# A four-layer decoder on one core: the first layer and the later ones in one block, with the fractal dimension beside them

## The diff under test

The three blocks become one, with no clearing and no barrier in it. Each lane takes layer 0 as "aabbabab": a is attention and retention of its next batch, b the butterfly MLP of its next batch; then it goes on with layers 1 to 3. A fifth program on each engine makes the butterfly weights, then the fractal dimension from the eight rows of batch 0 (a layer norm of those rows stands for the scaling to 0..1, which no comparison with the mean depends on), then circ, then the lifting of the later weights by a matmul with an identity whose row 0 is changed. x is worked on in x_all itself. The eps of a norm is added by a third group of statistics, so that GpSimd has one step per norm. The MLP mixture of layer 3 computes the hidden parts of four experts, then their four outputs, then adds those. ctx is transposed at the start of each batch, by TensorE and ScalarE. The ORDER strings are new for all engines.

```diff
-ORDER_FIRST = {
+ORDER = {
...
-ORDER_OTHERS = {
...
-        x = lane_sb("x", [SEQ, DIM])
...
-        stats = lane_sb("stats", [SEQ, 6])
+        stats = lane_sb("stats", [SEQ, 9])
...
             def mlp_hidden(self, u, e):
 
-                self.wait(gate_taken[u] if e == 0 else y_taken[u])
+                self.wait(gate_taken[u] if e == 0 else y_taken[u] if e == FOUR else h_ready[u])
...
-            def mlp_out(self, u, e):
+            def mlp_out(self, u, part):
                 self.wait(h_ready[u])
-                for c in range(4):
-                    a = (e * 4 + c) * 128
-                    last = nc.tensor.matmul(own[u][:, 0:128], plane(hidden[u], c), field("L3_ffn_W2")[:, a:a + 128],
-                                            start=(c == 0), stop=(c == 3))
+                for i in range(FOUR):
+                    for c in range(4):
+                        a = ((part * FOUR + i) * 4 + c) * 128
+                        last = nc.tensor.matmul(plane(own[u], i), plane(pT[u], i * 4 + c), field("L3_ffn_W2")[:, a:a + 128],
+                                                start=(c == 0), stop=(c == 3))
                 last.then_inc(y_psum[u], 1)
...
+            def later_weights(self):
+                self.pe.wait_ge(ctx_loaded, 16)
+                self.pe.wait_ge(later_in, 32)
+                self.pe.wait_ge(vector_side, 10)
+
+            def context(self, u, i):
+                self.pe.wait_ge(x_done[u], ROUNDS + i)
+                nc.tensor.transpose(own[u][:, 0:128], ctx_all[:, batch_columns(u, i)], ident).then_inc(attT_psum[u], 1)
                 yield
...
+            def batch(self, u, i):
+                self.x[u] = x_all[:, batch_columns(u, i)]
...
-                nc.vector.tensor_tensor(x[u][:, :], x[u][:, :], own[u][:, 0:128], ALU.add).then_inc(x_done[u], 1)
+                nc.vector.tensor_tensor(self.x[u], self.x[u], own[u][:, 0:128], ALU.add).then_inc(x_done[u], 1)
...
             def norm(self, u):
 
                 self.wait(var_ready[u])
-                nc.gpsimd.tensor_scalar(rs[u][:, 0:1], mv[u][:, 1:2], EPS_LN, None, ALU.add).then_inc(rstd_ready[u], 1)
-                self.wait(rstd_ready[u])
-                nc.gpsimd.tensor_tensor(rs[u][:, 1:2], rs[u][:, 0:1], minus_half[:, :], ALU.pow).then_inc(rstd_ready[u], 1)
+                nc.gpsimd.tensor_tensor(rs[u][:, 1:2], mv[u][:, 1:2], minus_half[:, :], ALU.pow).then_inc(rstd_ready[u], 1)
...
+        FIRST_STEPS = "aabbabab"
 
         def first_layer(s, u):
+            attended, through = iter(range(ROUNDS)), iter(range(ROUNDS))
+            for step in FIRST_STEPS:
+                if step == "a":
+                    yield from s.start(u, next(attended))
+                    yield from s.rope_attention(u)
+                    yield from s.retention(u)
+                else:
+                    s.batch(u, next(through))
+                    yield from s.butterfly_mlp(u)
+
+        def all_layers(s, u):
+            yield from first_layer(s, u)
+            settle(s.seen, u)
+            s.later_weights()
             for i in range(ROUNDS):
-                yield from s.start(u)
-                yield from s.rope_attention(u)
-                yield from s.retention(u)
-                yield from s.butterfly_mlp(u)
-                yield from s.ends(u, i * LANES + u)
...
+                yield from layers_1_to_3(s, u, i)
...
+                    sp.wait_ge(prep_taken, NS)
+                    sp.wait_ge(rel_loaded, 16)
+                    sp.wait_ge(vector_side, 10)
+                    sp.dma_start(pack["later"][:, :], dram["later"]).then_inc(later_in, 16)
+                    yield
+                    sp.wait_ge(later_in, 16)
+                    sp.wait_ge(scalar_side, 2 + len(pieces))
+                    sp.dma_start(pack["later"][0:1, 0:n_lifted], dram["lifted"]).then_inc(later_in, 16)
+                    yield
...
+                    pe.wait_ge(pool_side, 3)
+                    for i, (at, n) in enumerate(pieces):
+                        pe.wait_ge(later_in, 16)
+                        t.take_core(scalar_side, 3 + i)
+                        for c in range(0, n, 512):
+                            m = min(512, n - c)
+                            last = nc.tensor.matmul(core[:, c:c + m], lift[:, :], pack["later"][:, at + c:at + c + m],
+                                                    start=True, stop=True)
+                        last.then_inc(tensor_side, 1)
+                        yield
...
+                def fractal():
+                    dve.wait_ge(x_done[0], 1)
+                    head = x_all[0:HEAD_ROWS, 0:DIM]
+                    yield from v.after(nc.vector.bn_stats(head_stats, head))
+                    nc.vector.bn_aggr(head_mv, head_stats).then_inc(vector_side, 1)
...
+                    dve.wait_ge(tensor_side, 5)
+                    nc.vector.tensor_copy(circ[:, :], core[:, 0:128]).then_inc(vector_side, 1)
```

More of the change, by code:

```diff
@@ L294, in bias_rows @@
             return bias_bf[:, a:a + n]
-        def end_of_turn():
-            nums = [s.num for s in sems]
-            nc.gpsimd.sem_clear(range(min(nums), max(nums) + 1))
-            nc.all_engine_barrier()
         def over_heads(t, n=HEADS):
@@ L353, in chained, with settle @@
             return link
+        def settle(seen, u):
+            per_round = [(spread_clear, 1), (x_done, 1), (retained, 1), (var_ready, 3), (rstd_ready, 4), (xn_ready, 3),
+                         (psum_for_act, 6), (act_for_pe, 4), (dve_for_pe, 3), (psum_for_dve, 6), (proj_psum, 1),
+                         (k_ready, 1), (v_ready, 1), (expanded, 1), (shifted_psum, 1), (probs_ready, 2), (att_ready, 1),
+                         (h_psum, 1), (h_ready, 1), (kernel_ready, 1)]
+            for s, n in per_round:
+                seen.count[s[u].num] = ROUNDS * n
+            loads = 2 * STAGES0
+            for i, s in enumerate(coef_in):
+                if s in (bd_out[u], bd_out_late[u]):
+                    seen.count[s.num] = 16 * len(range(i, loads, COEF_SLOTS))
+            seen.count[bd_ready[u].num] = 16
+            seen.count[bd_back[u].num] = 1 if u == 0 else 0
         def batch_columns(u, i):
@@ L847, in mlp_mixture, with start @@
                 yield self.router(u, "L3_ffn_W_router")
-                for e in range(EXPERTS):
-                    yield self.mlp_hidden(u, e)
-                    yield self.mlp_out(u, e)
+                for part in range(2):
+                    for e in range(part * FOUR, part * FOUR + FOUR):
+                        yield self.mlp_hidden(u, e)
+                    yield self.mlp_out(u, part)
                 yield self.gate_transpose(u)
                 yield self.gate_bias(u, "L3_ffn_b2")
-            def start(self, u):
+            def batch(self, u, i):
+                pass
+            def start(self, u, i, rounds_done=0):
+                return
                 yield
-            def ends(self, u, b):
-                return
+            def later_weights(self):
[5 more added lines that the diff above has]
+                nc.tensor.transpose(own[u][:, 0:128], ctx_all[:, batch_columns(u, i)], ident).then_inc(attT_psum[u], 1)
                 yield
@@ L880, in norm_stats @@
             def norm_stats(self, u, one=False):
-                yield from self.after(nc.vector.bn_stats(stats[u][:, :], x[u][:, :]))
+                yield from self.after(nc.vector.bn_stats(stats[u][:, 0:6], self.x[u]))
                 nc.vector.bn_aggr(mv[u][:, :], stats[u][:, :]).then_inc(var_ready[u], 1)
@@ L885, in norm_stats, with later_weights, context, batch @@
                 yield
-                self.wait(rstd_ready[u], 2)
+                self.wait(rstd_ready[u])
                 at = slice(1 if one else 0, DIM)
-                nc.vector.tensor_scalar(xn[u][:, at], x[u][:, at], mv[u][:, 0:1], rs[u][:, 1:2], ALU.subtract, ALU.mult)\
+                nc.vector.tensor_scalar(xn[u][:, at], self.x[u][:, at], mv[u][:, 0:1], rs[u][:, 1:2], ALU.subtract, ALU.mult)\
                     .then_inc(xn_ready[u], 1)
                 yield
-            def start(self, u):
+            def later_weights(self):
+                self.dve.wait_ge(later_in, 16)
+            def context(self, u, i):
+                return
+                yield
+            def batch(self, u, i):
+                self.x[u] = x_all[:, batch_columns(u, i)]
+            def start(self, u, i, rounds_done=0):
+                self.batch(u, i)
+                if rounds_done:
+                    self.dve.wait_ge(x_done[u], rounds_done)
                 nc.vector.memset(value_slots(u)[:, :, :, HDIM:HDIM + 1], 1.0)
@@ L1039, in add_linear_experts, with mlp_out @@
                 self.wait(y_taken[u])
-            def mlp_out(self, u, e):
+            def mlp_out(self, u, part):
                 self.wait(y_psum[u])
-                self.add_expert(u, own[u][:, 0:128], e).then_inc(y_taken[u], 1)
+                for i in range(FOUR):
```

(182 more changed lines are left out.)

516 lines of the change are left out of this document (162 added, 354 removed).

## The computation

```python
# layer 0: rope attention, retention on ctx, butterfly MLP
# layer 1: wave filter + Golay code, masked cross-attention on ctx, mixture of 8 linear experts
# layer 2: relative attention, ReLU attention on ctx, mixture of 8 linear experts after an attention
# layer 3: geodesic attention, single-head attention on ctx, mixture of 8 MLPs (128 -> 512 -> 128)

# the filter of layer 1 hangs on one number taken from x after layer 0:
def _fractal_dimension(x):
    s = x.reshape(-1)
    sn = (s - s.min()) / (s.max() - s.min() + 1e-10)
    for sc in (2, 4, 8, 16, 32):
        blk = sn[:sc * sc]                      # the first 1024 values: 8 rows of batch 0
        counts.append(jnp.maximum(jnp.sum(blk > blk.mean()).astype(jnp.float32), 1.0))
    # slope of log(counts) over log(scales), clipped to 1..2
# real * exp(1j * phase) of that number and of the frequency scales the Fourier transform of x

def butterfly(y, weights, dim):                 # 9 stages of 2 x 2 products, up and down
    ...
```

## Where the time went without the edit

| | |
|---|---|
| time, median of 3 runs | 1633.69 us (1631.11 to 1636.87) |
| the profiled execution | 1633.41 us, span 1631.6 us |
| TensorE matmul busy | 1273.6 us, 78% of the span |
| VectorE busy | 992.6 us, 61% |
| ScalarE busy | 833.2 us, 51% |
| GpSimd busy | 347.8 us, 21% |
| chain that ended last | TensorE 46%, ScalarE 15%, VectorE 13% |

### Profiler output for the unedited kernel

The page is one execution under the profiler, slowest core; times in us unless marked ns, Lnnn a source line. Parts: engine busy times, 40 slices in busy tenths (PEclk is TensorE's granted clock), DMA queues, the critical chain, the costliest instruction groups (busy, mean ns, idle before and its releaser), DMA issues.

```text
span 1631.6 us, 30882 instructions
## 1 busy us (share of the span) xinstructions
PE 1273.6 (78%) x12244; PEld 921.0 (56%) x12244; DVE 992.6 (61%) x3020; ACT 833.2 (51%) x1555; POOL 347.8 (21%) x674
## 2 busy tenths in 40 slices
PE   2788885687777789887786999776797888867778
PEld 1455553355554577655554777544575675545568
DVE  7856564455567556565576655656665646676642
ACT  0355654235337863343659544337656543477572
POOL 4133332312112221120212211112122112112110
PEclk9999996598798789997787999887797999977988
DMA  8140001006500000232300003330200050220000
GB/s 284 53 183 1 2 1 61 1 1 139 115 7 1 1 3 3 67 73 60 65 2 1 3 3 67 67 65 20 46 1 4 1 122 13 66 65 2 1 4 4
DMA packets 75578, 68.50 MB, mean 42 GB/s; under 512 B 3485, under 2 KB 71205, under 8 KB 74921
## 3 DMA queue, kind: packets, MB, share of 16 engines
q1 hardware_dynamic: 74426, 64.07, 15.7%
q10 hardware_dynamic: 1008, 2.46, 0.4%
HBM read 40.27 MB, written 26.21 MB: 41 GB/s over the span
## 4 chain that ended last, share of the span: by engine, by line
PE 46%; ACT 15%; DVE 13%; issue 3%; DMA 2%; POOL 1%; SPq 0%; DVEq 0%; POOLq 0%
PE own L691 6%; PE own L699 6%; PE own L562 4%; DVE nmax L917 4%; PE core L543 4%; PE core L510 4%; ACT sx L1294 3%; PE own L683 3%; PE core L489 2%; PE core L523 2%; ACT L1486 1%; PE own L446 1%; DVE pT L931 1%; ACT sx L1364 1%; ACT sx L1365 1%
## 5 line engine op out<-in xcount | busy, mean ns | idle before, releaser
L1294 ACT ACTIVATE sx<-core 128x1024 f32<-128x1024 f32 x160 | 157.1, 1023 | 167.6 <-PE core L543 124.4
L1028 DVE SCALAR_TENSOR_TENSOR x<-own,gate,x 128x128 f32<-128x128 f32 x384 | 130.9, 347 | 141.8 <-PE own L699 108.0
L1523 POOL TENSOR_SCALAR rs<-mv 128x1 f32<-128x1 f32 x192 | 46.2, 241 | 656.5 <-DVE mv L882 656.3
L699 PE MATMUL own<-later,pT 128*128 128x128 f32 x1024 | 150.7, 296 | 28.0 <-ACT pT L1329 27.4
L917 DVE TENSOR_REDUCE nmax<-core 128x16 f32<-128x2048 f32 x64 | 146.4, 2287 | 39.5 <-PE core L510 39.0
L699 PEld LDWEIGHTS own<-later,pT 128*128 128x128 f32 x1024 | 134.5, 205 | 46.9 <-ACT pT L1329 41.0
L562 PE MATMUL own<-sx,v 128*32 128x128 f32 x3072 | 130.7, 302 | 38.6 <-ACT sx L1294 36.2
L691 PE MATMUL own<-xnT,later 128*128 128x128 f32 x1024 | 150.0, 295 | 7.2 <-DVE x L1028 6.7
L691 PEld LDWEIGHTS own<-xnT,later 128*128 128x128 f32 x1024 | 133.2, 204 | 26.2 <-DVE x L1028 14.8
L1532 POOL TENSOR_TENSOR kX<-qk,first 128x512 f32<-128x512 f32 x80 | 84.4, 1056 | 233.2 <-ACT qk L1257 122.4
L510 PE MATMUL core<-kX,qk 32*128 32x256 f32 x1280 | 103.4, 441 | 37.7 <-issue 15.7
(11 more groups left out here) (292 smaller groups left out, 2587.1 us busy)
## 6 DMA issues: line engine op xcount, KB each, us to landing
sx<-shift SPq DMA_DIRECT2D x64, 256.0 KB, 4.8
shift<-sx SPq DMA_DIRECT2D x32, 384.0 KB, 4.9
shift<-pT SPq DMA_DIRECT2D x32, 384.0 KB, 5.0
later<-in_butterfly SPq DMA_DIRECT2D x18, 512.0 KB, 6.7
later<-in_later SPq DMA_DIRECT2D x1, 7207.5 KB
pT<-in_later ACTq DMA_DIRECT2D x2, 1024.0 KB, 5.3
first<-in_first SPq DMA_DIRECT2D x1, 1066.5 KB
out<-x_all SPq DMA_DIRECT2D x16, 64.0 KB, 1.5
```

Source lines behind the costliest of these rows:

```text
L699: last = nc.tensor.matmul(own[u][:, 0:128], plane(hidden[u], c), field("L3_ffn_W2")[:, a:a + 128], start=(c == 0), stop=(c == 3))
L1028: return nc.vector.scalar_tensor_tensor(out=x[u][:, :], in0=y, scalar=gate[u][:, e:e + 1], in1=x[u][:, :], op0=ALU.mult, op1=ALU.add)
L1294: nc.scalar.activation(halves_of(sx[u])[:, half], halves_of(core)[:, half], ACT.Exp, scale=HSCALE)\
```

## Expected

The prediction took the kernel as bound mostly by TensorE in its steady stretch, but not at the seam, and summed 1634 - 48 + 8 - 10 - 8 - 9 - 3 = 1564 us, in 8 of 10 cases between 1530 and 1592 us.

## Timing with the edit

Faster: a run takes 3.7% less time than it did.

The changed kernel takes 1571.86 us (1569.93 to 1573.40, 4 runs) against 1632.4 us in the runs of before beside it: a ratio of 0.963, 95% interval 0.9594 to 0.9666, 61 us less. The profiled execution took 1572.45 us, with a span of 1570.7 us. Three blocks with two barriers are now one block.

The account below looks back on a forecast made before the run.

Parts of the forecast that it names:

- The seam: Between layer 0 and layers 1 to 3: 48 us and 10 us saved, less 8 us of added TensorE work.
- the gap: Between layer 0 and layers 1 to 3: the 48 us from 252 to 300 us were counted as gone.
- the half clock: From 260 to 320 us: without the pause, some 20 us of TensorE work runs at full clock, saving 10 us.
- new TensorE work: Near the end of layer 0: ten matmuls of up to 512 columns come to TensorE, costing some 8 us.
- the 250 us of the forecast: End of layer 0: the reload of the later weights (7.2 MB) should be in before then.
- The start: From 60 to 100 us: two attentions fill TensorE while butterfly weights are made; only 8 us saved, as VectorE is full.
- The norm: In each of 192 norms: a GpSimd step of 241 ns goes; a fifth of 46 us shows, 9 us saved.
- The grouped MLP: In the MLP mixture: its 300 us of matmuls stay and only hand-overs are saved, 3 us.

## Afterwards

### Why the prediction was right, and where two of its terms were not

**The main cause.** The change took 61 us off (ratio 0.963), and most of it is the seam between layer 0 and layers 1 to 3. The kernel before had 33 us there between the last matmul of layer 0 and the first with circ, and a TensorE at half its clock (0.50, the 1.2 GHz level) until some 20 us after. Three things removed that, each with its own number. The first is read from a trace, the others from runs:
- The work in the middle was cut or done elsewhere, and lost its barriers: with the chain for the fractal dimension left in the middle in its new form, and layer 0 not overlapped, the gap is 14 us instead of 33. That is 19 us; how much of it is the barriers was not tried.
- The chain was moved beside other batches: with layer 0 not overlapped, holding it back until layer 0 was done cost 11.5 us (1610.46 against 1598.93 us); its own length there was 10.3 us.
- The lanes cross the seam at different times: forcing all of layer 0 ahead of all of layers 1 to 3, with everything else as changed, cost 24 us (12 to 36). The drain brought the low clock back (0.56 to 0.70 from 270 to 320 us, while the changed kernel is granted 1.00 there). TensorE was busy for 36.5 of these 50 us; with each 10 us of the trace taken at its own granted clock that is 22 us of work at the full clock, so by this estimate some 14 of the 24 us are the clock's.

Together 55 us, less 9 us for the lift matmuls that are now TensorE's: 46 of the 61 us.

**The seam: right.** The forecast had 48 us for the gap and 10 us for the half clock, less 8 us of new TensorE work, 50 us in all. The runs give 46. The reason was right as well: the side chain and the 7.2 MB of weights stay hidden. The load is issued at 183.8 us, and the lift matmuls run from 235.6 to 248.2 us beside layer 0. The DMA queues are quiet again from 202 us, well before the 250 us of the forecast. What came late is the lift, which stands further back in TensorE's order: the lifted row is sent at 249.3 us, the first matmul with circ comes at 255.8 us, and layer 0 ends only at 285.7 us.

**The start: 8 us forecast, none found.** Attention of two batches was to fill TensorE while the butterfly weights are made. It did in part: 63 us of matmuls in the first 100 us instead of 53 (547 records instead of 485). But the granted clock over these 100 us was 0.85 instead of 0.93, and 0.50 from 80 to 95 us, so by busy time times clock the lead is 4 us and not 10 (an estimate). And VectorE makes both the weights and its part of attention. It was the full engine already (10.00 of 10 us from 60 to 70 us before, though only 11.7 of 20 from 80 to 100 us), and with twice the attention in its queue the last copy of the weights for the MLP started at 90.9 instead of 80.5 us. With all of layer 0 forced ahead and the 8.7 us of lift matmuls taken off, layer 0 ends at 273 us instead of 270. The prediction named the full VectorE and still counted 8 us. That this is the reason is argued from the traces: the new order of layer 0 was not run without the other work that now runs beside it.

**The norm: right, 9 us forecast, 8 measured.** Putting the second GpSimd step back cost 8 us, and taking it out of the kernel before, alone, saved 8 us (5 to 11). It is a sixth of the 46 us that 192 steps of 241 ns add up to, where the forecast took a fifth.

**The grouped MLP: 3 us forecast, its worth not measured.** The prediction held that the MLP keeps its 300 us of matmuls and saves hand-overs only. The busy time of the output matmuls fell from 150.7 to 125.3 us, which looks like a miss, but little of it is shown to be time won. In the kernel before, a group of four mostly had the next step right behind it: behind 104 of 113 groups the next matmul starts before the last one of the group has ended, so most of these ends cost nothing. Counted only until the next matmul starts, the output matmuls took 135.7 us before and 120.9 after. Within a group the starts of records at the full clock are 112 ns apart in both kernels; what differs is the clock: 162 of the 1024 records were over 330 ns long before, and 56 are now. TensorE's idle time ahead of the MLP's two kinds of matmuls fell from 35.2 (28.0 and 7.2) to 27.5 us (4.3 and 23.2), which are the hand-overs. The grouping alone in the kernel before, in orders laid out for single experts, took 64 us more and says nothing of its worth; the changed kernel was not run without it.

One run does show what a real stop costs. With TensorE made to wait for its own result after every four output matmuls, the changed kernel took 17 us more (8 to 27 by the two intervals) and these matmuls 148.6 us. There are 32 bursts with 3 such stops each, and (148.6 - 125.3) / 96 is 0.24 us a stop, in which there are also more records at the low clock (130 of 1024 instead of 56); at the full clock the next record starts 332 ns after the last one instead of 112. The Trainium skill, "TensorE: Matmul & The Clock Gate", section "Step-by-step: what each phase is for", says that a single isolated matmul "can't hide its drain" while in a stream the drain of one overlaps the filling of the next. This kernel agrees in kind. The section "Single matmul latency" of the same page of the Trainium skill puts the constant part for a bf16 matmul at about 166 ns at the full clock; the 0.22 to 0.24 us measured here, on fp32 and with the semaphore in them, are more.

**What stays open.** From the first matmul with circ to the end the kernel before needed 1329 us, and the changed kernel with layer 0 forced ahead 1311 us (284.9 to 1595.8 us): 18 us less. At most 8 of them are the norm's. The other 10 or more lie with the grouping, the new orders and the sixteen transposes of ctx, which stand on each lane's path now. The forecast had 3 us there, and none of the three was tried alone in the changed kernel. Single executions differ by a few microseconds, so the 10 us are rough.

In sum, the seam gave some 46 us instead of 50, the norm 8 instead of 9, the start cost some 3 instead of giving 8, and some 10 us came in layers 1 to 3 where the forecast had 3. That is 61 us instead of 70, and 1564 us was 8 us too low. The main term and its reason were right; that the total came out so near is in part luck, as the start and layers 1 to 3 erred in opposite directions. The terms were measured by undoing them one at a time, and nothing shows that they add exactly.

### What to carry to other kernels

A serial stretch between two full ones can cost more than its length: here it made the lanes drain and refill, and TensorE restarted at half its clock. Look for what the stretch really depends on (here eight rows of one batch), cut it first, and then let lanes cross at different times. Before counting on idle time of one engine, ask which engine would have to feed it; if that one is full, starting other work early can delay the rest. When the busy time of one line falls, look at what starts behind it and at the engine's total before calling it time won: the end of a group costs nothing if another lane's step follows at once, and 0.22 to 0.24 us here if the engine must wait for it.

### What the runs showed of the hardware

- The clock stayed low for tens of microseconds after a pause. Before, it was 0.50 from 260 to 320 us, although TensorE was busy for 10.00 of the last 10, and 0.71 from 320 to 330 us. In the kernel with layer 0 forced ahead TensorE was busy for 6.91 us of 260 to 270 at 0.91, then 6.02 and 5.20 us of the next two tens at 0.58 and 0.59, and it was back at 1.00 only from 320 us.
- A wait of TensorE for its own result after a group of four fp32 matmuls of 128 columns costs 0.22 us from start to start at the full clock (332 against 112 ns), and 0.24 us by the busy time of the line.
- Not of the chip but as unexpected, the price of a stale order: the grouped MLP in places laid out for the alternating one made the kernel 64 us slower, although the busy time of its output matmuls was 21 us less. TensorE's busy time as a whole was 13 us more.
